# Later stages placed inside the attention's steps: stage D from its fourth chunk, the output product, the second normalisation and one half of the routing

## The edit

- Only chunks 0 to 2 of stage D stay in the dense stage. Chunks 3 to 7 are done inside the attention's steps, one in two steps, each part at a fixed place in a step (`d_chunk`).
- F of chunk c is done in the attention's steps 5 + 2c and 6 + 2c (`f_chunk`), G in steps 13 to 16 for the first half of the tokens and 21 to 24 for the second (`g_group`). The first half's scatter stands behind step 17 on GpSimd. All 25 steps are written out; before, four steps were the body of a loop.
- PSUM pairs 2, 3 and 4, 5 are handed out in the order of their uses, by scores and by the parts placed in between; each use waits until the use two before it has been emptied (`pair`, `emptied`).
- The query and key columns are laid out anew, with the first halves of the queries beside the second halves of the keys and the other way round. Two products per chunk replace four, and each is multiplied by both rotation tables. The number of vector instructions stays.
- Stage D's scaling of the input moves from VectorE to ScalarE, as does G's. Some tiles that the attention shared with D (row maxima, outputs, split parts) get places of their own, and the routing's small tiles leave the stack of keys.

```diff
-START["F"] = list(range(NCH))
-START["G"] = [c // 4 * 4 + 6 + c % 4 // 2 for c in range(NCH)]
+DF = 3
+START["D"] = START["D"][:DF]
+STEPS = B + 9
+def d_chunk(s, k):
+    c, odd = divmod(s + 5 - k, 2)
+    return c if not odd and DF <= c < NCH else None
+def f_chunk(s, k):
+    c, odd = divmod(s - 5 - k, 2)
+    return c if not odd and 0 <= c < NCH else None
+def g_group(s, k):
+    g, other = divmod(s - 13 - k, NCH)
+    return g if other == 0 and 0 <= g < GROUPS_G else None
+def pair_uses():
+    some = lambda *chunks: any(c is not None for c in chunks)
+    uses = [use for c in range(DF) for use in (("AB", c), ("VF", c - DF))]
+    for s in range(STEPS):
+        for g in range(NG):
+            if 0 <= s - 2 < B:
+                uses.append(("S", s - 2, g))
+            if g == 1:
+                if some(d_chunk(s, 0), f_chunk(s, 0)):
+                    uses.append(("T", s))
+                if some(d_chunk(s, 1)):
+                    uses.append(("AB", d_chunk(s, 1)))
+                if some(g_group(s, 1)):
+                    uses.append(("G", g_group(s, 1), 0))
+            if g == 3:
+                if some(g_group(s, 1)):
+                    uses.append(("G", g_group(s, 1), 1))
+                if some(g_group(s, 2)):
+                    uses.append(("L", g_group(s, 2)))
+            if g == 4 and some(d_chunk(s, 1), f_chunk(s, 1)):
+                uses.append(("VF", s))
+            if g == 5 and g_group(s, 3) == 0:
+                uses.append(("N", 0))
+    return uses
+USES = pair_uses()
+def pair(*use):
+    first = 2 + 2 * (USES.index(use) % 2)
+    return first, first + 1
 def dense(parts):
     steps = {}
     for n, (stage, lag, part) in enumerate(parts):
-        for c in range(NCH):
+        for c in range(len(START[stage])):
             steps.setdefault(START[stage][c] + lag, []).append((n, c, part))
...
+        def emptied(*use):
+            n = USES.index(use)
+            if n < 2:
+                return [(s_kvC.sem, s_kvC.done(NCH - 1)), (s_sig.sem, s_sig.done(NCH - 1))]
+            kind, *which = USES[n - 2]
+            if kind == "S":
+                return [(s_exp.sem, s_exp.done(which[0], which[1] + 1))]
+            if kind == "AB":
+                return [(s_rot.sem, s_rot.done(which[0]))]
+            if kind == "G":
+                return [(s_xTG.sem, s_xTG.done(4 * which[0] + 2 * which[1] + 1))]
+            if kind == "L":
+                return [(s_lg.sem, s_lg.done(which[0]))]
+            if kind == "N":
+                return [(route_v, ROUTED[0])]
+            t, turned = which[0], kind == "T"
+            d, f = (which[0] + DF, None) if t < 0 else (d_chunk(t, 1 - turned), f_chunk(t, 1 - turned))
+            by = []
+            if d is not None:
+                by.append((s_hpD.sem, s_hpD.done(d)) if turned else (s_v.sem, s_v.done(d)))
+            if f is not None:
+                by.append((s_xTF.sem, s_xTF.done(f)) if turned else (s_new.sem, s_new.done(NEW0["F"] + f)))
+            return by
         block = ctx.enter_context(nc.Block())
...
+            for s in range(B + 2):
+                if LANES <= s < B:
+                    load_stack(s, s % LANES, s // LANES)
+                if s >= 2:
+                    max_rows(s - 2, (s - 2) % LANES, (s - 2) // LANES)
+                c = d_chunk(s, 4)
+                if c is not None:
+                    store_parts(c, c % 2, c // 2)
...
+            def attend(s):
+                for g in range(NG):
+                    if 0 <= s - 2 < B:
+                        cut_future(s - 2, s % 2, g)
+                    if g == 0 and f_chunk(s, 2) is not None:
+                        add_streams(f_chunk(s, 2))
+                    if g == 2 and 0 <= s - 1 < B:
+                        spread_values(s - 1, s - 1, 0)
+                    if g == 3 and d_chunk(s, 0) is not None:
+                        keep_d(d_chunk(s, 0), 0, 0)
+                    if g >= 4 and d_chunk(s, 1) is not None:
+                        rotate(d_chunk(s, 1), g - 4)
+                    if g >= 4 and d_chunk(s, 2) is not None:
+                        low_parts(d_chunk(s, 2), g - 4)
+            for s in range(STEPS):
+                attend(s)
+                if s == 17:
+                    pool.wait_ge(zeroed, 32 * GROUPS_G)
+                    pool.wait_ge(route_v, ROUTED[0])
+                    for t in range(GT):
+                        scatter(0, t)
...
+            def attend(s):
                 for g in range(NG):
+                    if 0 <= s - 2 < B:
+                        b = s - 2
+                        act.wait_ge(s_ST.sem, s_ST.done(b, g + 1))
+                        act.wait_ge(s_pv.sem, s_pv.done(b, g + 1 - PTS))
+                        first = pair("S", b, g)[0]
+                        nc.scalar.activation(Pt[:, (NG * b + g) % PTS, :].rearrange("p (k n) -> p k n", k=2),
+                                             ps[:, first:first + 2, :], ACT.Exp, scale=SCALE).then_inc(s_exp.sem, 1)
+                    if g == 1 and 0 <= s - 3 < B:
+                        take_outputs(s - 3, 1)
+                    if g == 4 and 0 <= s - 2 < B:
+                        take_outputs(s - 2, 0)
+                    c = d_chunk(s, 2)
+                    if c is not None and g < 2:
+                        high_part(c, g)
+                    c = d_chunk(s, 0)
+                    if c is not None and g == 1:
+                        turned_d(c, c % 2, 0)
+                        first_tap(c, c % 2, 0)
+                    if g == 1 and f_chunk(s, 0) is not None:
+                        turned_f(f_chunk(s, 0))
+                    if c is not None and g == 3:
+                        keep_d(c, 0, 0)
+                    c = d_chunk(s, 2)
+                    if c is not None and g in (3, 4):
+                        middle_part(c, g - 3)
+                    c = d_chunk(s, 1)
+                    if c is not None and g == 4:
+                        copy_values(c, 0, 0)
+                    c = d_chunk(s + 1, 0)
+                    if c is not None and g == 3:
+                        scale_d(c, c % 2, 0)
+                    if g_group(s, 0) is not None and 2 <= g:
+                        scale_g(g_group(s, 0), range((g - 2) * TPC, (g - 1) * TPC))
+                    if g_group(s, 1) is not None and g in (2, 4):
+                        turned_g(g_group(s, 1), g // 2 - 1)
+                    if g_group(s, 2) is not None and g == 4:
+                        take_logits(g_group(s, 2))
...
+            def rotation(c, k):
+                    n, term, table = ((0, 0, 0), (1, 1, 1), (0, 1, 1), (1, 0, 0))[k]
+                    if k % 2 == 0:
+                        dve.wait_ge(s_mmD.sem, s_mmD.done(c, k // 2 + 1))
+                    if k < 2:
                         dve.wait_ge(s_full.sem, s_full.done(c, n - 1))
-                        dve.tensor_tensor(
-                            rot[:, n, k, :].rearrange("p (s t) -> p s t", s=SPC),
-                            ps[:, 1 + 2 * n + k, :].rearrange("p (s t) -> p s t", s=SPC),
-                            rope[:, k:k + 1, :].to_broadcast([P, SPC, T]), ALU.mult).then_inc(s_rot.sem, 1)
+                    dve.tensor_tensor(two(rot[:, n, term, :]), two(ps[:, pair("AB", c)[k // 2], :]),
+                                      rope[:, table:table + 1, :].to_broadcast([P, SPC, T]), ALU.mult)\
+                        .then_inc(s_rot.sem, 1)
...
+            def attend(s):
                 for n in range(NS):
+                    if s < B:
+                        maximum(s, s % 2, n)
+                    if n == 1 and 0 <= s - 1 < B:
+                        minus_max(s - 1, (s - 1) % LANES, (s - 1) // LANES)
+                    if n == 7 and 0 <= s - 3 < B:
+                        normalise(s - 3, 1)
+                    if n == 0 and 0 <= s - 3 < B:
+                        normalise(s - 3, 0)
+                    c = d_chunk(s, 2)
+                    if c is not None and n in (3, 5):
+                        remainders[n // 2 - 1](c, c % 2, 0)
+                    c = d_chunk(s, 0)
+                    if c is not None and n == 9:
+                        convolve(c, c % 2, 0)
+                    c = d_chunk(s, 1)
+                    if c is not None and n in (4, 5):
+                        rotation(c, 2 * n - 8)
+                        rotation(c, 2 * n - 7)
+                    if n == 10 and f_chunk(s, 1) is not None:
+                        add_f(f_chunk(s, 1), f_chunk(s, 1) % 2, 0)
+                    if n == 11 and g_group(s, 2) is not None:
+                        pick_expert(g_group(s, 2))
+                    if n == 11 and g_group(s, 3) is not None:
+                        place_tokens(g_group(s, 3))
+            routes = [0]
...
+            def turn_d(c, u, turn_):
+                pe.wait_ge(*scaled("D", c))
+                if c < DF:
+                    pe.wait_ge(s_xT.sem, s_xT.done(TR0["C"] + NCH - 1))
```

(130 more changed lines are left out.)

421 lines of the change are left out of this document (175 added, 246 removed).

## What the kernel has to compute

```python
def _attn(x, ln_w, ln_b, conv_w, attn_w, proj_w, n_head):      # stage D, attention, product F
    h = _layernorm(x, ln_w, ln_b)
    hc = jax.lax.conv_general_dilated(...)                      # three taps along time, per channel
    q, k, v = jnp.split(h @ attn_w, 3, axis=-1)                 # 16 heads of 8
    q = q * cos + _rotate_half(q) * sin
    k = k * cos + _rotate_half(k) * sin
    scores = jnp.einsum('bqhd,bkhd->bhqk', q, k) / jnp.sqrt(jnp.float32(D))
    scores = jnp.where(causal, scores, jnp.float32(-1e+30))
    p = jax.nn.softmax(scores, axis=-1)
    y = jnp.einsum('bhqk,bkhd->bqhd', p, v).reshape(B, T, C)
    return y @ proj_w

def _moe(x, ln_w, ln_b, router_w, expert_wv, expert_proj):      # stage G and the expert blocks
    h = _layernorm(x, ln_w, ln_b)
    expert_idx = jnp.argmax(h @ router_w, axis=-1)              # one of 4 experts for each token
    ...                                                         # gated expert, 128 -> 2 x 512 -> 128
```

## The kernel as it stood

| | |
|---|---|
| time, median of 3 runs | 680.68 us (678.34 to 683.28) |
| profiled execution | 684.84 us, span 683.1 us, mean granted clock 0.862 |
| busy over the span | PE 534.4, DVE 407.8, ACT 323.8, POOL 280.7 us |
| 200 to 220 us (stage D) | PE busy 14.40, DVE 15.68, POOL 14.95 us of 20, clock 0.83 |
| 220 to 240 us (stage D) | PE 13.12, DVE 15.51, POOL 16.71, clock 0.78 |
| 240 to 260 us (end of D, first scores) | PE 17.24, DVE 14.61, POOL 9.81, clock 0.67 |
| 420 to 440 us (attention) | PE 19.31, DVE 15.74, ACT 11.45, POOL 8.66, clock 1.00 |
| 480 to 500 us (F and G) | PE 17.63, DVE 11.32, clock 0.59 |
| 500 to 520 us (routing, scatter) | PE 8.61, DVE 12.78, POOL 13.16, clock 0.50 |
| 540 to 560 us (expert blocks) | PE 18.84, clock 1.00 |

### Its profile

The page is one execution under the profiler, slowest core; times in us unless marked ns, Lnnn a source line. Parts: engine busy times, 40 slices in busy tenths (PEclk is TensorE's granted clock), DMA queues, the critical chain, the costliest instruction groups (busy, mean ns, idle before and its releaser), DMA issues.

```text
span 683.1 us, 12608 instructions
## 1 busy us (share of the span) xinstructions
PE 534.4 (78%) x3786; PEld 309.6 (45%) x3787; DVE 407.8 (60%) x1087; ACT 323.8 (47%) x553; POOL 280.7 (41%) x320
## 2 busy tenths in 40 slices
PE   0767576856477789999999999977826999999994
PEld 0433463423243332444444444436825465656653
DVE  4257689899587777777778777713673222222221
ACT  1859475723155530655656556671302344434441
POOL 0335512743178860344443444452045166622222
PEclk9879776988777765999999999995555799999998
DMA  7000150000014554212222122013013133121100
GB/s 217 1 0 1 52 243 1 0 1 1 0 47 109 137 144 120 50 50 84 62 60 81 48 82 59 2 50 136 1 48 119 47 90 93 58 75 50 57 23 10
DMA packets 35656, 42.82 MB, mean 63 GB/s; under 512 B 6799, under 2 KB 29970, under 8 KB 34848
## 3 DMA queue, kind: packets, MB, share of 16 engines
q1 hardware_dynamic: 30272, 34.40, 17.5%
q0 software_dynamic: 2752, 6.32, 2.7%
q10 hardware_dynamic: 2592, 1.61, 0.9%
HBM read 24.44 MB, written 17.99 MB: 62 GB/s over the span
## 4 chain that ended last, share of the span: by engine, by line
PE 47%; issue 17%; DVE 14%; POOL 9%; ACT 5%; SPq 4%; DVEq 2%; DMA 2%; POOLq 0%; ACTq 0%
PE ps L1355 11%; PE ps L1261 7%; PE ps L1209 5%; PE ps L1371 5%; PE ps L1143 4%; POOL XN L519 3%; PE ps L1229 3%; PE ps L1272 3%; ACT stack_k L762 2%; SPq L386 2%; PE ps L1325 2%; DVE mix L927 2%; POOL rv L501 2%; PE ps L1217 2%; SPq L407 2%
## 5 line engine op out<-in xcount | busy, mean ns | idle before, releaser
L995 DVE TENSOR_REDUCE M<-ps 128x2 f32<-128x512 f32 (+1 forms) x192 | 125.6, 684 | 39.1 <-PE ps L1209 37.3
L730 ACT ACTIVATE Pt<-ps 128x1024 f32<-128x1024 f32 x96 | 98.0, 1025 | 71.0 <-PE ps L1217 70.3
L544 POOL TENSOR_SCALAR_AFFINE_SELECT Pt<-Pt 128x512 f32<-128x512 f32 (+1 forms) x96 | 75.5, 787 | 124.4 <-ACT Pt L730 124.3
L1098 DVE TENSOR_TENSOR gv<-tr,ps 128x512 f32<-128x512 f32 x38 | 26.1, 688 | 105.7 <-ACT tr L768 105.7
L1355 PE MATMUL ps<-stack_q,stack_k 128*128 x152 | 78.8, 642 | 10.4 <-ACT stack_k L762 10.4
L1209 PE MATMUL ps<-stack_k,stack_q 48*128 48x256 bf16 (+1 forms) x512 | 80.1, 260 | 0.0
L586 POOL DMA_INDIRECT out<-stack_k x38 | 37.5, 987 | 86.0 <-DVE stack_k L1108 85.1
L1217 PE MATMUL ps<-stack_q,stack_k 50*128 50x128 bf16 (+1 forms) x512 | 71.0, 248 | 0.0
L1261 PE MATMUL ps<-Pt,Vx 128*32 128x128 f32 (+1 forms) x1024 | 61.5, 334 | 5.0 <-ACT xs L721 4.0
L1178 PE MATMUL ps<-ga,W_qk 128*128 128x512 f32 x64 | 41.9, 816 | 21.6 <-DVE mix L964 17.5
L768 ACT ACTIVATE tr<-ps 128x512 f32<-128x512 f32 x38 | 22.7, 597 | 63.1 <-PE ps L1355 63.1
(11 more groups left out here) (153 smaller groups left out, 1020.4 us busy)
## 6 DMA issues: line engine op xcount, KB each, us to landing
qk_parts<-Pt SPq DMA_DIRECT2D x64, 96.0 KB, 2.2
stack_k<-sorted_rows SPq DMA_DIRECT2D x38, 128.5 KB, 2.2
stack_q<-qk_parts SPq DMA_DIRECT2D x32, 96.0 KB
stack_k<-qk_parts SPq DMA_DIRECT2D x32, 96.0 KB
sorted_rows<-stack_q SPq DMA_DIRECT2D x2, 1285.0 KB, 9.6
sorted_rows<-stack_q SPq DMA_DIRECT2D x2, 1156.5 KB, 7.2
X<-in_x SPq DMA_DIRECT2D x8, 256.0 KB, 7.7
stack_q<-qk_parts SPq DMA_DIRECT2D x32, 64.0 KB
```

The costliest lines, as they stand in the source:

```text
L544: pool.affine_select(part, part, pattern=[[0, 2 * nh], [1, P]], compare_op=ALU.is_ge, fill=zero, base=0, channel_multiplier=-1).then_inc(s ...
L730: nc.scalar.activation(Pt[:, (NG * u + g) % PTS, :].rearrange("p (k n) -> p k n", k=2), ps[:, 2 + 2 * (g % 2):4 + 2 * (g % 2), :], ACT.Exp ...
L995: dve.tensor_reduce(to, src, AX_X, ALU.max).then_inc(s_max.sem, 1)
```

## Timing with the edit

The kernel now needs 1.9% more time.

The changed kernel takes 694.38 us, median of 4 runs (691.09 to 697.16), against 681.09 us before (678.34 to 683.28). The ratio is 1.0194 with a 95% interval of 1.015 to 1.0238: about 13 us slower. The prediction was 654 us.

A forecast was written before the change was run, and what follows sets the result against it. PE was taken to bound the attention (19.09 of 20 us busy, full clock). Scores start near 211; 214 us plus 35 of work and 15 of stalls end near 475; 26 behind, then 154 of blocks: 654 us, range 634 to 678.

The forecast's parts named there:

- 15 us of stalls: Attention: VectorE gets nearly 3 us more in D's steps with about 2.6 free, and scores wait for maxima; adds 15 us.
- 35 us of placed work: Attention: work placed inside adds 35 us: five D chunks 18, seven F chunks 11, routing one half 6.
- the strongest way to the other side: Attention: gaps in PE's stream drop the clock to 0.59, ten steps grow 6 us each, about 710 us; slower 0.12.
- Five D chunks: Attention's steps: each D chunk placed inside costs 3.5 us of PE at full clock, five cost 18.
- Routing one half: Attention's steps: routing one half of the tokens inside adds 6 us.
- 3 us added where 2.6 were free: D's steps in the attention: VectorE gets nearly 3 us more with about 2.6 free of 12.
- the 6 us for the first stacks: Before the first scores: storing and loading stacks takes back some 6 us of the saving; scores start near 211.
- What the five moved chunks save: Dense stage: five D chunks leave at 8.63 us each, saving 43 us before the first scores.
- the halved products quicken the dense chunks: Dense stage: halved query and key products may quicken the three remaining D chunks a little; counted as nothing.
- The stretch behind the attention: Behind the attention: last F chunk, second half's normalisation and logits form a serial chain of about 26 us, where 67 stood.
- the expert blocks kept their 154 us: Expert blocks: they start near 501 instead of 529, 28 us earlier, and their 154 us stay.

## Review

### Why the prediction was wrong

**The direction was wrong, and one mechanism inside the attention's steps did most of it.** The forecast was 654 us with a range of 634 to 678; the kernel takes 694.38, 1.0194 times the time before. In a step of the attention TensorE makes six groups of scores (0 to 5) and VectorE twelve row maxima (0 to 11). Five of the steps (2, 4, 6, 8 and 10) also carry the query and key products of a chunk of stage D and VectorE's four rotations of them. The main cause is a gap in TensorE's stream in each of these five steps, 1.96 us in four of them and 2.44 in step 2. Group 3's turned scores (made a second time, transposed) reuse the PSUM pair of the query and key products and wait until VectorE has rotated it empty, and the rotations stand one maximum too late in VectorE's program. After the gap the granted clock falls from 2.4 to 1.2 GHz for 6.8 us. With nothing changed but the rotations issued one maximum earlier, the gap is 0.16 us (0.64 in step 2), the clock stays, and the kernel takes 671.7 us (ratio to before 0.9859, 0.9809 to 0.9909). That is 22.7 us less than 694.4, more than the 13 us by which the change lost.

**The clock is the larger part of it.** With the wait kept and only useless products put into the gap, which write again what stands there, PE's idle time there is still 1.19 us, but the clock stays at 1.00 in steps 4, 6, 8 and 10, such a step takes 17.4 us instead of 20.4, and the kernel 681.4 us. So at least 13 of the 22.7 us are the clock. The other 10 are the wait itself and, in part, the clock again: in step 2 the useless products left a gap of 1.67 us and the clock still fell, and there moving the rotations gained 4.0 us more, against 1.4 to 1.6 in each of the other four.

**The failed step: 15 us of stalls, added as idle time with the clock left at full.** The prediction let the attention grow from 214 us by 35 us of placed work and these 15 us of stalls, to 264; it grew to 292.3. With the gap gone it takes 268.3 us (218.4 to 486.7), so 24 of the 28 us too many are the gap and the clock behind it. The possibility stood in the prediction as the strongest way to the other side (a falling clock costs 6 us in each of ten steps, 710 us), with its mechanism named: vector work and shared PSUM pairs open gaps. It was given 12 in 100. It came true in smaller size, about 3 us in each of four steps and once more in step 2. The profile before held a warning: the same engine, 17.63 of 20 us busy behind the attention, ran at a mean of 0.59, while 19.31 of 20 ran at 1.00. I took the full clock in the attention for granted although the change put new waits into it.

**Of the 35 us of work, D was priced well and the routing too low.** Five D chunks were to add 18 us. With the rotations earlier, the nine steps 2 to 10 take 134.6 us, and 117.9 with all of stage D back in the dense stage: 16.7 us. Routing one half was to add 6 us. TensorE's own work for it is that (5.7 us), but with this half routed behind the attention again steps 13 to 17 fall by 12.5 us: the rest is waiting. With the rotations earlier, steps 13 to 17 take 82.9 us, where they took 56.4 in the kernel before, and hold 16.9 us of idle TensorE at a mean clock of 0.90. That the sum of work and stalls (50 us forecast, 53.7 measured with the gap gone) comes out so close is in part luck: the 15 us of stalls covered, among other things, what the routing cost beyond its price.

**The wait could have been read from the diff.** The use order of the pairs is fixed by the program: query and key products in group 1, and their pair again in group 3. VectorE's place for the rotations is behind maxima 4 and 5. Group 3's first score, number 6, needs maximum 4 alone for its own bank. But the turned scores beside it share the pair with the query and key products, and so had to wait for maximum 4, two rotations, maximum 5 and two more rotations, 0.64 us for each rotation. I argued from VectorE's load (3 us added where 2.6 were free) instead of from the order. Load was not the cause: VectorE is busy for 110.2 us in steps 2 to 10 as built and for 109.3 with the rotations earlier, while the steps take 156.4 and 134.6 us.

**The start: the 6 us for the first stacks were mis-sized.** The first scores were expected at 211 and came at 219.7. What the five moved chunks save was right: 43 us forecast, and the dense stage's last product ends 45.6 us earlier (201.0 instead of 246.6). But then PE waits 18.7 us for the first stack (the queries and keys as the score products need them, stored to DRAM and loaded again), where I had estimated 6 and where it was idle for 0.83 before. SyncE issues the stack's first load at 211.97, behind the stores of all three chunks, although the stack needs only the first chunk. That the halved products quicken the dense chunks, which I counted at nothing, is small: with all of stage D outside, but everything else of the change kept and the stack loads late as before, the first scores start at 241.8 instead of 247.5, and the kernel takes 678.45 us (ratio 0.9951, 0.9912 to 0.9991). So as built, D inside loses 16 us, and with the rotations earlier it wins 7.

**What was right.** The stretch behind the attention fell from 66.9 to 27.9 us (26 predicted), and the expert blocks kept their 154 us. Most of what was saved there was spent inside: steps 13 to 17 of the attention, which now hold the second normalisation and the first half's routing, take 85.2 us, where before they took 56.4. With the routing of the first half moved behind the attention again, on top of the earlier rotations, the steps fall by 12.5 us, the stretch behind grows by 16.0 and the kernel takes 675.07 instead of 671.7 us. The half that can be routed early is nearly even, not a gain of the size of 39 us that the stretch alone suggests.

### What to carry to other kernels

When work is put into a loop that keeps TensorE continuously busy, follow each shared buffer from its filler to its next user and place the engine that empties it so that it is done before then; an engine's free time per step does not tell this. Price a gap of some 2 us in TensorE's stream not as 2 us but with the products that follow at half clock, here 3 us more. When a stage is cut short in front of another, look for the transfers that its length used to hide, and for their place in the queue: here three chunks left 18.7 us of waiting in the open, 11.0 of them before the first load was issued. Don't take a stage's pace from its last chunk (6.1 us here, where earlier ones lie 7.5 to 9.0 us apart).

### What the runs showed of the hardware

A gap of 1.96 us in TensorE's stream (busy for 12.67 of 14.2 us in a step between) was followed by 6.8 us at 1.2 GHz in four steps of four; a gap of 1.19 us at the same place was not, in four of four. In step 2, where the clock had risen from 1.2 GHz only some 3 us before the gap, gaps of 2.44 and 1.67 us were followed by a fall and one of 0.64 us was not. The fall comes 0 to 1.6 us after the work has resumed, so the cost falls on instructions that have nothing to do with the wait. Eight mask products of 256 columns in a row took 1.04 us, where one alone shows 0.27: the time of one product in a profile doesn't say what eight of them fill.
